# Level weights of a gated slot attention in 32-column tiles, with the placing, three products and the gate pieces moved to other engines and places

## The chip, the cores and the metric

The program runs on the 8 cores of one Trainium2 chip. Each pair of cores takes one of four batches and computes its whole attention; the last layer is split between the two cores. There is no exchange between cores. The metric is the device time of one execution, in microseconds (us), on the slowest core. Each core has a TensorE (PE in the profile, with its weight loads as PEld), a VectorE (DVE), a ScalarE (ACT), a GpSimd (POOL) and a SyncE (SP), which here issues the DMAs.

## The reference, cut to what matters

```
q = conv_silu(h @ Wq);  k = conv_silu(h @ Wk)          # short convolution of 4 taps, then silu
v = conv_silu(h @ Wv);  w = l2norm(conv_silu(h @ Ww))
g = log_sigmoid(h @ Wf1 @ Wf2);  beta = sigmoid(h @ Wb)
def step(carry, xs):                                   # over 256 time steps, 16 heads, 128 slots
    gt = exp(g_t);  bw = b_t * w_t
    Sk = Sk * gt[None, :] + k_t[:, None] * bw[None, :]
    Sv = Sv * gt[:, None] + bw[:, None] * v_t[None, :]
    a  = softmax(q_t @ Sk * SCALE)
    o_t = a @ Sv
o = rmsnorm(o) * norm_w * sigmoid(h @ Wg1 @ Wg2 + bg2)
x = layernorm(x + o @ Wo)
x = layernorm(x + experts_by_token_id(x, ctx))         # 4 experts
x = layernorm(x + mixture_of_experts(x))               # 6 experts, the best 2 of each batch
```

All of it is fp32.

## The kernel before

**Groups.** Each core treats the 16 heads in four groups of four heads, h = 0 to 3. A group's data is 1024 columns wide: 4 heads times 256 time steps, with the 128 slots or features on the partitions. The groups run one after another in `body`, and each engine has its own hand-written order; semaphores alone tie them together. A short setup stands ahead of the four groups, and the two expert layers behind them.

**The scan without a scan.** The time steps are treated by levels 1 to 8. At level l, blocks of 2^(l-1) steps meet their left neighbours, with decays and suffix products kept in `lev` (p and q of a level). So both the logits (through Sk) and the outputs (through Sv) are sums over levels.

**One group, in four parts.** (1) The *logits levels*: for each level TensorE makes the pairs (`a_level`, into bank MP), the transposes of the suffixes (`t_level`, bank TP) and the level's logits (`s_level`, bank SP). VectorE masks the pairs (`mask`) and scales the logits (`scale`), ScalarE keeps and gathers, GpSimd updates p and q and adds the levels into `s_t`. (2) The *softmax*: `s_t` is transposed, VectorE takes the maxima, ScalarE the exponentials, TensorE transposes them back, and VectorE and ScalarE copy a half each into `a_t` (semaphores `ats[0]`, `ats[1]`). I call the moment at which both halves stand T0. (3) The *weights phase*: the weight of time step j for time step t is a sum of one product per level. W0 (`bw_t` against `a_t`) gives the diagonal; for each level in `W_ORDER` GpSimd scales the probabilities (`ap_t`, line 1488), TensorE multiplies them with q of the level, and VectorE copies the elements that belong to the level into `wd_t` with a predicated copy (lines 1251 and 1263), which sets `wps`. Only then is the bank free for the level after next. Level 8 goes to `wx_t` by ScalarE. (4) The *outputs* (lines 762 and 765): `wd_t` and `wx_t` against the transposed values `vc_t`, then the norm, transposes (line 781), the gate, and the product with Wo of the group before (line 597).

**Pieces.** The projections of the next group are cut into 12 pieces, two each for w, k, q, v (0 to 7, eight matmul records of 256 columns) and for the decay and the output gate (8 to 11, four records). TensorE puts them between its own steps: pieces 1 to 5 in logits levels 1 to 5, 6 and 7 around the softmax, 8 to 11 in the weights phase. Each goes to the bank J[i % 2], from which ScalarE takes the first tap (line 871) and VectorE adds three more (line 1112, six instructions for a piece), or from which ScalarE takes the sigmoid (lines 885 and 889). A piece waits until its bank has been emptied.

**What ends a group for the next.** VectorE's `first_logits` (lines 1145 and 1150) makes `bw_t` and the diagonal logits in `s_t` for the next group. It waits for GpSimd's product with beta (line 1419) and for ScalarE's logarithms and exponentials of the norm of w. `bw_t` starts GpSimd's updates of the next group, and the squares' sums and the output norm stand behind it on VectorE.

## Time and profile before

| | before |
|---|---|
| median of 3 runs | 319.03 us (318.88 to 319.12) |
| the profiled execution, its own time | 318.02 us |
| its span on the slowest core (core 1) | 315.9 us; the 8 cores 313.2 to 315.9 |
| PE busy | 290.8 us (92%), 1984 matmul records |
| PEld busy | 253.4 us (80%) |
| DVE busy | 221.9 us (70%), 440 instructions |
| ACT busy | 192.7 us (61%), 360 instructions |
| POOL busy | 159.6 us (51%), 140 instructions |

The profiled execution took 2.1 us more than its span. A busy share is an average over the parts of a group, which have different limits. A matmul is shown as two records, and a record's duration holds its latency in the array, so the cost of a batch of matmuls is read from the distance between the starts of neighbouring batches. PEclk is the granted clock of TensorE: 1.00 is 2.4 GHz, the lower level is 1.2 GHz.

### The profile page before, as it was taken

How to read it: one execution, taken by the hardware profiler on the slowest of the kernel's cores; microseconds unless marked ns; L12 is line 12 of the kernel's file. 1: busy time of each engine (PE TensorE's matmuls, PEld its weight loads, DVE VectorE, ACT ScalarE, POOL GpSimd, SP SyncE). 2: the span in 40 equal slices, each digit the busy share in tenths (PEclk: the TensorE clock that was granted, in tenths of full speed). 3: DMA queues.
4: the chain of work that ended last, by engine and by line, in shares of the span. 5: the costliest groups of instructions: out<-in, count | busy, mean ns of one | idle time of the engine just before them, and what ended most of it. 6: DMA issues, size and time to landing. Idle time of an engine off the chain costs nothing. (4 is left out here: it accounts for less than half of the span.)

```text
span 315.9 us, 5456 instructions; the slowest of 8 cores (313.2 to 315.9 us)
## 1 busy us (share of the span) xinstructions
PE 290.8 (92%) x1984; PEld 253.4 (80%) x1984; DVE 221.9 (70%) x440; ACT 192.7 (61%) x360; POOL 159.6 (51%) x140
## 2 busy tenths in 40 slices
PE   6999899999988999999899999989989897999694
PEld 5676788988957899897789998968978697788592
DVE  1586698989838898895669989956745654546462
ACT  1388989859666994595588846954894401213060
POOL 0215299555556984174788831747899372000000
PEclk9899999999999999999999999999999899999879
DMA  7957731202111221021030000017420000000000
GB/s 174 322 106 259 238 131 64 62 11 67 35 53 50 66 70 66 11 91 33 2 133 3 0 3 0 0 39 275 115 86 2 0 2 2 0 0 0 2 1 17
DMA packets 6250, 20.46 MB, mean 65 GB/s; under 512 B 832, under 2 KB 1232, under 8 KB 5968
## 3 DMA queue, kind: packets, MB, share of 16 engines
q1 hardware_dynamic: 6224, 20.12, 20.5%
q8 instruction: 16, 0.26, 0.3%
q14 instruction: 10, 0.08, 0.1%
HBM read 19.97 MB, written 0.15 MB: 64 GB/s over the span
## 5 line engine op out<-in xcount | busy, mean ns | idle before, releaser
L1112 DVE SCALAR_TENSOR_TENSOR pre<-j,taps_t,pre 128x255 f32<-128x255 f32 (+2 forms) x192 | 77.9, 473 | 15.1 <-ACT pre L871 15.1
L508 PE MATMUL j<-x_t,wts 128*128 128x256 f32 x256 | 62.2, 387 | 4.6 <-DVE pre L1112 2.5
L508 PEld LDWEIGHTS j<-x_t,wts 128*128 128x128 f32 x256 | 47.3, 192 | 14.1 <-issue 8.5
L1488 POOL TENSOR_TENSOR ap_t<-a_t,lev 128x512 f32<-128x512 f32 x28 | 36.2, 1307 | 40.6 <-ACT a_t L1049 24.9
L1468 POOL TENSOR_TENSOR s_t<-s_t,tm_t 128x512 f32<-128x512 f32 x28 | 35.9, 1283 | 19.4 <-DVE tm_t L1196 19.1
L871 ACT ACTIVATE pre<-j,taps_t 128x256 f32<-128x256 f32 x64 | 26.7, 470 | 21.8 <-PE j L508 21.8
L1263 DVE COPY_PREDICATED wd_t<-msk,t 128x512 f32<-128x512 uint8 (+1 forms) x28 | 24.9, 890 | 17.0 <-PE t L548 7.9
L738 PEld LDWEIGHTS t<-ap_t,lev 128*128 128x128 f32 x256 | 30.4, 195 | 1.9 <-issue 1.6
L738 PE MATMUL t<-ap_t,lev 128*128 128x64 f32 x256 | 30.3, 276 | 1.2 <-DVE wd_t L1263 1.2
L667 PE MATMUL s<-am_t,rt_t 128*128 128x128 f32 x224 | 29.9, 278 | 1.4 <-issue 0.6
L667 PEld LDWEIGHTS s<-am_t,rt_t 128*128 128x128 f32 x224 | 27.2, 192 | 2.6 <-issue 1.0
L1196 DVE TENSOR_TENSOR tm_t<-s,lev 128x512 f32<-128x512 f32 x28 | 19.3, 691 | 12.9 <-PE s L667 12.9
L1501 POOL TENSOR_TENSOR sm<-sm 128x2 f32<-128x2 f32 (+1 forms) x3 | 2.0, 654 | 48.8 <-DVE sm L1314 48.8
L631 PEld LDWEIGHTS m<-pre,ap_t 128*128 128x128 f32 x192 | 24.6, 191 | 1.3 <-issue 0.5
L631 PE MATMUL m<-pre,ap_t 128*128 128x128 f32 x192 | 25.4, 275 | 0.0
L1445 POOL TENSOR_TENSOR lev<-lev 128x512 f32<-128x512 f32 x20 | 24.7, 1234 | 0.0
L1437 POOL TENSOR_TENSOR lev<-lev 128x512 f32<-128x512 f32 x20 | 22.7, 1137 | 3.5 <-ACT lev L982 3.5
L1007 ACT ACTIVATE rt_t<-t 128x512 f32<-128x512 f32 x28 | 16.4, 585 | 9.7 <-PE t L647 9.7
L1015 ACT ACTIVATE a_t<-lev 128x512 f32<-128x512 f32 x24 | 15.4, 641 | 4.2 <-POOL lev L1445 2.7
L1179 DVE TENSOR_TENSOR am_t<-m,cst 128x512 f32<-128x512 f32 x24 | 16.4, 682 | 1.0 <-PE m L631 1.0
L934 ACT ACTIVATE ap_t<-pre 128x512 f32<-128x512 f32 x24 | 15.1, 630 | 2.3 <-PE m L631 2.3
L876 ACT ACTIVATE pre<-pre 128x1024 f32<-128x1024 f32 x16 | 16.2, 1048 | 0.1
(187 smaller groups left out, 557.4 us busy)
## 6 DMA issues: line engine op xcount, KB each, us to landing
wts<-in_w_proj SPq DMA_DIRECT2D x16, 512.0 KB, 4.4
wts<-in_w_mix SPq DMA_DIRECT2D x1, 2259.0 KB, 10.1
wts<-in_w_low SPq DMA_DIRECT2D x8, 256.0 KB, 2.8
beta_b<-beta_scratch SPq DMA_DIRECT2D x4, 512.0 KB, 5.5
wo_t<-in_w_o SPq DMA_DIRECT2D x4, 512.0 KB, 5.5
pre<-in_w_ctx SPq DMA_DIRECT2D x1, 1024.0 KB, 7.0
cst<-in_consts SPq DMA_DIRECT2D x1, 576.0 KB, 10.7
og_t<-in_masks SPq DMA_DIRECT2D x1, 288.0 KB, 9.6
```

What stands on the lines that cost most here:

```text
L508: mm = nc.tensor.matmul(out, wts[:, o:o + P], x_t[:, c * T:(c + 1) * T], start=(c == 0), stop=(c == DC - 1))
L631: mm = nc.tensor.matmul(out[:, b * P:(b + 1) * P], left_stationary(keys, kl_t, b, l), right_of_batch(queries, b, l), start=True, stop=True)
L667: mm = nc.tensor.matmul(out[:, b * P:(b + 1) * P], buf(rt_t, l)[:, b * P:(b + 1) * P], buf(am_t, l)[:, b * P:(b + 1) * P], start=True, sto ...
L738: mm = nc.tensor.matmul(out[:, i * w2:(i + 1) * w2], q_of(par, l)[:, i * P:(i + 1) * P], ap[:, i * w2:(i + 1) * w2], start=True, stop=True)
L871: nc.scalar.activation(pt(par, which)[:, s * T:(s + 1) * T], J[i % 2][:, j * T:(j + 1) * T], ACT.Copy, scale=tap_col(h, s, which, TAPS - 1 ...
L1112: nc.vector.scalar_tensor_tensor(y[:, n:T], J[i % 2][:, j * T:(j + 1) * T - n], tap_col(h, s, which, TAPS - 1 - n), y[:, n:T], ALU.mult, A ...
L1196: nc.vector.tensor_tensor(compact(buf(tm_t, l), l), compact(SP_[l % 2][:, :], l), decay, ALU.mult).then_inc(sms, 1)
L1263: nc.vector.copy_predicated(right(wd_t[rows, :], l), compact(msk[rows, (l - 1) * HALF:l * HALF], l), compact(TP[k % 2][rows, :], l)).then_ ...
L1437: nc.gpsimd.tensor_tensor(halves(p_of(par, l), u)[:, :, 1, :], hp[:, :, 1, :], hp[:, :, 0, u - 1:u].to_broadcast([P, N // (2 * u), u]), AL ...
L1445: nc.gpsimd.tensor_tensor(halves(q_of(par, l), u)[:, :, 0, :], halves(qv, u)[:, :, 0, :], hp[:, :, 1, u - 1:u].to_broadcast([P, N // (2 * ...
L1468: nc.gpsimd.tensor_tensor(dst, dst, src, ALU.add).then_inc(sas, 1)
L1488: nc.gpsimd.tensor_tensor(compact(ap_t[:, k % APS * HALF:(k % APS + 1) * HALF], l), right(a_t[:, :], l), factor, ALU.mult).then_inc(aps, 1)
```

## The change

1. **W0 and levels 1 to 5 in tiles.** In a block of 128 steps these levels connect only steps inside the same 32. So TensorE computes, for each of the 32 pieces of 32 steps, a 32-row tile instead of the whole 128 rows: 32 matmuls with 32 stationary columns and 16 moving ones (32 for W0) in place of 8 matmuls with 128 stationary and 64 moving columns. The four tiles of a block go to four partition ranges of the bank. Level 1, until now a sum by a matrix of ones, takes the same form.
2. **Near weights in a tile of their own.** VectorE multiplies W0 with a small diagonal mask into the 256 columns of `ws_t`, and copies 128 columns per level into it with a predicated copy. The masks come ready-made as bytes; GpSimd's spreading of masks in the first group goes.
3. **Placing.** GpSimd copies `ws_t` into `wd_t` in four copies of 32 partitions, one behind the other. Level 6 is placed by VectorE (two copies of 32 partitions), level 7 by ScalarE.
4. **Products.** GpSimd scales 5 of the 8 probabilities, VectorE 3 (`AP_VECTOR`, the 2nd, 4th and 6th). There are 6 buffers instead of 3. The banks of the weights are TP and SP in turn (`WB`).
5. **Pieces.** The gate pieces 8 to 11 stand in logits levels 6 to 8, piece 6 behind the transposes of the logits, piece 7 behind W0. ScalarE takes the sigmoids ahead of the exponentials, with two table loads.
6. **Values and silus.** The values are transposed in the weights phase, behind the second product, and their silu and copy stand there too.

```diff
+ORDER = (0, 1, 2, 3, 4, 5, 8, 9, 10, 11, 6, 7)
+WB = [SP_[0], SP_[1], TP[0], TP[1], SP_[0], SP_[1], TP[0], TP[1], SP_[1]]
 # TensorE
-                if l < LEVELS - 2:
-                    piece(l)
-            piece(LEVELS - 2)
-            values(h, par)
+                if l < LEVELS:
+                    piece(ORDER[l])
+            piece(ORDER[LEVELS])
+            piece(ORDER[LEVELS + 1])
...
-            piece(LEVELS - 1)
-            pe.wait_ge(vcs, 2 * h + 2)
+            piece(2 * T_V)
+            pe.wait_ge(ams, 7 * h + 7)
...
+            def near_tiles(bank, stationary, moving, width):
+                for i in range(NBLK):
+                    for q in range(P // TS):
+                        n = i * (P // TS) + q
+                        mm = nc.tensor.matmul(bank[q * TS:(q + 1) * TS, i * width:(i + 1) * width],
+                                              stationary[:, n * TS:(n + 1) * TS], moving[:, n * width:(n + 1) * width],
+                                              start=True, stop=True)
+                return mm
+            pe.wait_ge(ats[0], h + 1)
+            pe.wait_ge(ats[1], h + 1)
+            near_tiles(WB[0], bw_t, a_t, TS).then_inc(w_d, 1)
+            piece(2 * T_V + 1)
             for k, l in enumerate(W_ORDER, 1):
-                pe.wait_ge(aps, 8 * h + k)
-                if k <= 2:
+                if k in AP_VECTOR:
+                    pe.wait_ge(apv, vector_products(h, k))
+                else:
+                    pe.wait_ge(aps, pool_products(h, k))
+                if k in (2, 3):
                     pe.wait_ge(mxs, 2 * h + 2)
-                else:
-                    pe.wait_ge(wps, 8 * h + k - 1)
+                elif 4 <= k <= 7:
+                    pe.wait_ge(wsl, 6 * h + k - 3)
+                elif k == 8:
+                    pe.wait_ge(wsl, 6 * h + 6)
...
+                if k == 2:
+                    values(h, par)
+                if k == 5 and not last:
+                    pe.wait_ge(vcs, 2 * h + 2)
+                    w_norms(h + 1)
 # diagonal(h + 1), second half
+                if half and h > 0:
+                    pe.wait_ge(wxs, h)
 # ahead of the outputs
-            pe.wait_ge(wps, 8 * h + 8)
+            pe.wait_ge(wps, 4 * (h + 1))
+            pe.wait_ge(w6s, 2 * (h + 1))
+            pe.wait_ge(w7s, h + 1)
 # VectorE, weights phase
+            scaled_probs(2)
+            next_weights(h, 1)
+            nc.vector.tensor_tensor(tiles(ws_t[:, :], TS), tiles(WB[0][:, 0:NBLK * TS], TS),
+                                    diag_mask.unsqueeze(1).to_broadcast([P, NBLK, TS]), ALU.mult).then_inc(wsl, 1)
+            dve_taps(dve, h + 1, nxt, 2 * T_V)
+            scaled_probs(4)
+            for k, l in enumerate(W_ORDER[:W_SMALL], 1):
+                nc.vector.copy_predicated(right(ws_t[:, :], l), compact(msk[:, (l - 1) * TR:l * TR], l),
+                                          compact(WB[k][:, 0:TR], l)).then_inc(wsl, 1)
+                if k == 2:
+                    scaled_probs(6)
+            qk_product(h + 1, nxt)
+            qk1_product(h + 1, nxt)
...
 # GpSimd, behind its products
+            pool.wait_ge(wsl, 6 * h + 6)
+            for q in range(P // TS):
+                if q:
+                    pool.wait_ge(wps, 4 * h + q)
+                nc.gpsimd.tensor_copy(tiles(wd_t[rows, :], P)[:, :, q * TS:(q + 1) * TS],
+                                      tiles(ws_t[rows, :], TS)).then_inc(wps, 1)
```

On TensorE, from the last transposes of the first group's softmax (`m<-cst,am_t`) to the outputs' start. The names are out<-in, then rows by columns and the count. Before:

```order
L701 MATMUL m<-cst,am_t 128x128 x8
L710 MATMUL s<-a_t,bw_t 128x128 x8
L512 MATMUL j<-f_t,wts 128x256 x2
L738 MATMUL t<-ap_t,lev 128x64 x8
L512 MATMUL j<-f_t,wts 128x256 x2
L738 MATMUL t<-ap_t,lev 128x64 x24
L512 MATMUL j<-g_t,wts 128x256 x4
L548 MATMUL m<-rt_t,ones_f 128x512 x2
L548 MATMUL t<-ap_t,ones_f 128x512
L733 MATMUL t<-ap_t,lev 32x32 x16
```

The same stretch of TensorE in the changed kernel:

```order
L730 MATMUL m<-cst,am_t 128x128 x8
L740 MATMUL s<-a_t,bw_t 32x32 x32
L535 MATMUL j<-x_t,wts 128x256 x4
L740 MATMUL s<-ap_t,lev 32x16 x32
L740 MATMUL t<-ap_t,lev 32x16 x32
L599 MATMUL m<-cst,pre 128x128 x8
L740 MATMUL t<-ap_t,lev 32x16 x32
L740 MATMUL s<-ap_t,lev 32x16 x32
L740 MATMUL s<-ap_t,bw_t 32x16 x32
L575 MATMUL m<-rt_t,ones_f 128x512 x2
L769 MATMUL t<-ap_t,lev 32x32 x16
```

The gate pieces (`j<-f_t`, `j<-g_t`) have left this stretch, a piece of the values' projection (`j<-x_t`) and the transposes of the values (`m<-cst,pre`) have come in, and the six products have four times as many matmuls.

On VectorE, the weights phase of the first group. Before, from the selection of the diagonal (`wd_t<-msk,s`) to `bw_t`:

```order
L1251 COPY_PREDICATED wd_t<-msk,s 128x512 x2
L1258 SCALAR_TENSOR_TENSOR sm<-sm 128x8
L1263 COPY_PREDICATED wd_t<-msk,t 128x256x2
L1263 COPY_PREDICATED wd_t<-msk,t 128x128x4
L1134 TENSOR_TENSOR tm_t<-pre 128x1024
L1263 COPY_PREDICATED wd_t<-msk,t 128x64x8
L1263 COPY_PREDICATED wd_t<-msk,t 128x32x16
L1137 TENSOR_TENSOR qk_t<-pre 128x512
L1263 COPY_PREDICATED wd_t<-msk,t 128x512
L1263 COPY_PREDICATED wd_t<-msk,t 128x16x32
L1263 COPY_PREDICATED wd_t<-msk,t 64x8x64
L1145 TENSOR_TENSOR bw_t<-pre,rt_t 128x1024
```

In the changed kernel, from the copy of the probabilities (`a_t<-m`) to the fourth of the five selections:

```order
L1264 COPY a_t<-m 128x512
L1238 TENSOR_TENSOR ap_t<-a_t,lev 128x512
L1280 TENSOR_TENSOR ws_t<-s,cst 128x256
L1149 SCALAR_TENSOR_TENSOR pre<-j,taps_t,pre 128x255 x2
L1149 SCALAR_TENSOR_TENSOR pre<-j,taps_t,pre 128x254 x2
L1149 SCALAR_TENSOR_TENSOR pre<-j,taps_t,pre 128x253 x2
L1238 TENSOR_TENSOR ap_t<-a_t,lev 128x512
L1291 COPY_PREDICATED ws_t<-msk,s 128x64x2
L1291 COPY_PREDICATED ws_t<-msk,t 128x32x4
L1238 TENSOR_TENSOR ap_t<-a_t,lev 128x512
L1291 COPY_PREDICATED ws_t<-msk,t 128x16x8
L1291 COPY_PREDICATED ws_t<-msk,s 128x8x16
```

The products (`ap_t<-a_t,lev`) are new, and the selections are 128 columns wide instead of 512 (the four shapes are levels 2 to 5). Behind these rows stand the selection of level 1, both products of q and k (`tm_t<-pre`, `qk_t<-pre`), the two copies that place level 6, six taps of piece 7, the sum of the exponentials and `bw_t`. Before, the taps of pieces 6 and 7 and the sum of the exponentials all stood ahead of the first selection.

## Rows read from the trace of the kernel before

**Rows 1.** Windows, core 1: PE, PEld, DVE, ACT, POOL busy us (count), PEclk, DMA, GB/s.

```profile
134.00:155.00 21.00, 19.66 (x162) 16.40 (x163) 14.94 (x23) 15.58 (x22) 13.70 (x10) 1.00 0.17 51
223.00:241.00 18.00, 16.58 (x132) 14.91 (x132) 10.64 (x16) 15.53 (x30) 18.00 (x17) 1.00 0.28 89
246.00:252.00 6.00, 4.96 (x26) 3.97 (x25) 4.37 (x9) 2.77 (x9) 1.86 (x2) 0.81 0.00 0
```

**Rows 2.** Timeline of TensorE, second group: start, duration (us), line, operation, count, [idle].

```profile
133.97 2.02 PE L710 MATMUL s<-a_t,bw_t 128*128 128x128 f32 x16
135.83 1.03 PE L512 MATMUL j<-f_t,wts 128*128 128x256 f32 x4
136.69 1.90 PE L738 MATMUL t<-ap_t,lev 128*128 128x64 f32 x16
...
141.65 3.76 PE L738 MATMUL t<-ap_t,lev 128*128 128x64 f32 x32 [0.41 <-DVE wd_t L1263]
...
148.74 1.02 PE L548 MATMUL t<-ap_t,ones_f 128*128 128x512 f32 x2
149.69 0.70 PE L733 MATMUL t<-ap_t,lev 128*32 128x32 f32 x32
151.32 1.12 PE L733 MATMUL t<-ap_t,lev 128*64 128x64 f32 x16 [0.93 <-DVE wd_t L1263]
...
155.08 0.61 PE L762 MATMUL m<-vc_t,wd_t 128*128 128x128 f32 x4
...
161.22 1.89 PE L508 MATMUL j<-x_t,wts 128*128 128x256 f32 x8
162.94 1.04 PE L781 MATMUL s<-cst,am_t 128*128 128x128 f32 x8
```

**Rows 3.** Timeline of the other engines, second group.

```profile
131.38 2.18 ACT L1046 ACTIVATE am_t<-t,sm 128x128 f32<-128x128 f32 x8 [0.44 <-DVE sm L1224]
138.82 1.34 DVE L1251 COPY_PREDICATED wd_t<-msk,s 128x512 f32<-128x512 uint8 x2
145.49 1.27 POOL L1488 TENSOR_TENSOR ap_t<-a_t,lev 128x512 f32<-128x512 f32 x1 [0.51 <-PE t L738]
146.14 1.17 DVE L1137 TENSOR_TENSOR qk_t<-pre 128x512 f32<-128x512 f32 x1
151.08 2.35 POOL L1419 TENSOR_TENSOR pre<-pre,beta_b 128x1024 f32<-128x1024 f32 x1
155.30 1.23 DVE L1145 TENSOR_TENSOR bw_t<-pre,rt_t 128x1024 f32<-128x1024 f32 x1 [2.03 <-ACT rt_t L918]
166.84 2.42 DVE L1112 SCALAR_TENSOR_TENSOR pre<-j,taps_t,pre 128x255 f32<-128x255 f32 x6
```

**Rows 4.** Instructions of one line, all groups: duration ns min/median/max, first and last start, forms.

```profile
L733 PE MATMUL t<-ap_t,lev x192: 189/196/241, 89.5 to 263.3; 128*32 128x32 f32 x128, 128*64 128x64 f32 x64
...
L1263 DVE COPY_PREDICATED wd_t<-msk,t x28: 708/730/1316, 80.0 to 263.6; 128x512 f32<-128x512 uint8 x24, 64x512 f32<-64x512 uint8 x4
```

**Rows 5.** Timeline: setup, the first group's W0 and end, the third group's.

```profile
33.81 0.68 DVE L1137 TENSOR_TENSOR qk_t<-pre 128x512 f32<-128x512 f32 x1
...
73.77 1.47 PE L710 MATMUL s<-a_t,bw_t 128*128 128x128 f32 x11
...
96.44 1.29 DVE L1150 TENSOR_TENSOR s_t<-s,bw_t 128x512 f32<-128x512 f32 x2
...
100.75 1.16 PE L781 MATMUL s<-cst,am_t 128*128 128x128 f32 x8 [1.29 <-DVE am_t L1282]
...
196.02 2.02 PE L710 MATMUL s<-a_t,bw_t 128*128 128x128 f32 x16
...
223.27 1.04 PE L781 MATMUL s<-cst,am_t 128*128 128x128 f32 x8
```

**Rows 6.** Timeline of the last group's weights phase.

```profile
250.14 3.95 POOL L1488 TENSOR_TENSOR ap_t<-a_t,lev 128x512 f32<-128x512 f32 x3 [5.54 <-ACT a_t L1049]
...
265.40 0.68 PE L762 MATMUL m<-vc_t,wd_t 128*128 128x128 f32 x4 [0.78 <-ACT wx_t L1055]
```

217 lines of the change are left out of this document (105 added, 112 removed).

## The prediction, made before the changed kernel ran

> **What bounds the kernel now.** I read the windows first, then the timeline of one group, then the places where a group hands over to the next. In the second group's weights phase TensorE is busy 19.66 of 21 us, at the full clock, while VectorE has 14.94 and GpSimd 13.70 [rows 1]. So TensorE's own work sets the length there, and its two visible stalls are short: 0.41 and 0.93 us, both for VectorE's predicated copies [rows 2]. It is otherwise in the last group, which has no pieces to put between: in the stretch 223 to 241 GpSimd is busy all 18.00 us, and the outputs start at 265.40, 15.3 us after GpSimd's first product at 250.14 [rows 1, 6]. At the hand-over the first group's next transposes wait 1.29 us for VectorE (100.75), the third group's come without a wait (223.27) [rows 5]. So a faster weights phase is worth its full gain only until VectorE or GpSimd is late at the hand-over.
>
> **TensorE's products.** Costs are distances between starts. W0 takes 1.86 us (133.97 to 135.83), a level's product 1.86 (3.76 for two, 1.90 for one), level 1 as a sum 0.95 (148.74 to 149.69) [rows 2]. The six batches cost 1.86 + 4 x 1.8 + 0.95 = 10.0 us for a group. The new form has 64 records of 32 stationary columns each. Its nearest row is level 6, which has this form already, in 32 records: 0.70 us, of which about 0.2 is the last one's latency, so 0.5 us, or 16 ns a record [rows 2, 4]. That gives 1.0 us a batch, 6.0 for six. From below: level 6 uses two of the four column ranges in turn, the new batches use all four; if four run beside each other a batch costs 0.5. From above: the records of 64 columns (level 7) cost (1.12 - 0.22)/16 = 56 ns, which would be 3.6 us a batch. I take 1.0, since level 6 has the same stationary width; half as many moving columns in five of six batches I count at nothing.
>
> The Trainium skill (TensorEngine Tiling (Array Packing), Performance Considerations) puts a fixed overhead of about 60 cycles on each matmul; by that page, at 2.4 GHz, 32 matmuls cost an estimated 0.8 us a batch and the small moving side buys nothing. The trace does not contradict it: 16 matmuls of level 6 took 0.5 us. By it the six batches would be 4.8 us instead of 6.0, and the forecast lower by at most 1.2 us in the groups in which TensorE is last.
>
> **The softmax, second group.** A gate piece costs 0.86 us, a projection piece 1.72, the transposes of the values about 0.9 (half of W0's 16 records) [rows 2]. Into the stretch before the logits' transposes come four gate pieces (3.4), out go piece 6 and the values (2.6): +0.8 on TensorE, partly in places where level 8 waited for VectorE. ScalarE gets more: two table loads and four sigmoids ahead of the exponentials, which I work out to start 1.2 us later than 131.38 [rows 3], and the first tap of piece 6 (0.8 us) now stands between the exponentials and the copy of `a_t`, so T0 comes at about 136.1 where W0 started at 133.97 [rows 2]. **The softmax part gets 2.1 us longer**, and TensorE has about 1.2 us of nothing ahead of W0.
>
> **The weights phase from T0.** TensorE: W0 1.0, piece 7 to 2.7, levels 2 and 3 to 4.7, values to 5.6, level 4 to 6.6, level 5 (VectorE's second product is there at 6.3, below) to 7.6, level 1 to 8.6, the norm of w (four records of 512 columns, 1.7) to 10.3, level 6 0.5, level 7 0.95, level 8 0.95: 12.7; then the diagonal 1.7, its second half behind ScalarE's copy of level 8, which the first half hides: **14.4 for the outputs' start**, against 21.1 from W0's start before (133.97 to 155.08). So in the second group the outputs come at 150.5 instead of 155.08. If the five batches with 16 moving columns cost half, it is still 13.5, since then level 5 waits for its product.
>
> GpSimd hides behind that. Five products of 1.3 (3.95 for three [rows 6]) with VectorE's products between them end at 7.6; the near selections are there at about 9.1; four placing copies of 32 partitions x 256 columns are not in the trace. From below a quarter of a 256-column operation, 0.3 each, from above 0.65 (half of 1.27 [rows 3]), with hand-overs 1.4 to 3.0 in all: they end at 10.5 to 12.1, ahead of 14.4. If they were 1 us each, they would be late by less than 1 us. The product with beta behind them (2.35 [rows 3]) ends by 14.5; VectorE wants it at about 15.8.
>
> **VectorE** is the one that gets late. Busy time from the copied probabilities to the diagonal logits' end was 14.94 in the window and 2.5 behind it (1.23 + 1.29 [rows 3, 5]): 17.4 us. Out go the selections, 1.34 [rows 3] + 5 x 0.73 + 2 x 1.31 [rows 4] less overlap: 7.2. In come the diagonal's 256 columns 0.4, three selections of a quarter of the width at 0.25, two fine ones at 0.37, two copies for level 6 at 0.4 (2.7 together), three products at 0.6, and two taps that stood before T0 (0.7): 15.4 us.
>
> To this come waits for GpSimd. The row that shows them: the product of q and k of 512 columns took 0.68 us in the setup, with GpSimd idle [rows 5], and 1.17 at 146.14, when GpSimd's product ran from 145.49 to 146.76 [rows 3]; 146.76 + 0.6 is where it ended. VectorE's three new products read two operands from SBUF as that one does, and each meets GpSimd's row of products: a wait of 0 to 1.3 us each, 3 together, and about 0.4 at the placing. **VectorE ends at T0 + 18.8.** From below, without any wait, T0 + 15.8 (beta's and ScalarE's waits included).
>
> The Trainium skill (SBUF — State Buffer, Who interferes with whom) says that a VectorE instruction with two SBUF inputs and a GpSimd instruction that reads SBUF exclude each other for the whole instruction, whichever comes first. The trace agrees with it in the pair just given. It speaks against this change: a product moved to VectorE doesn't run beside GpSimd's, so eight products take about 5 x 1.3 + 3 x 0.6 = 8.3 us instead of the 6.5 that two free engines would need.
>
> **The hand-over.** In the first group the transposes of the outputs came 3.0 us after the diagonal logits' end (97.73 to 100.75 [rows 5]): two sums, the norm's chain and the first scaling. So VectorE allows them at T0 + 21.8. TensorE arrives 7.86 us after the outputs' start in a group with a product with Wo and a next piece (155.08 to 162.94 [rows 2]), at T0 + 22.3. In the third group, which has no next piece, that is 1.7 less, 20.6; in the first, which has no product with Wo (7.86 less 1.72 for the piece and 2.7 for the outputs leaves 3.4 for it), 18.9.
> - First group: ScalarE is also rid of a silu and two table loads in its levels, so T0 comes only 1.3 us behind the old start of W0 (73.77), at 75.1; transposes at 96.9 instead of 100.75 [rows 5]: **3.9 us**.
> - Second group: 136.1 + 22.3 = 158.4 instead of 162.94: **4.5 us**, VectorE half a microsecond ahead of TensorE.
> - Third group: as the second, 62.05 us later (W0 at 133.97 and 196.02), so T0 at 198.2 without the gains before it, transposes at 220.0 instead of 223.27 [rows 5]; but the last group's levels hang on GpSimd (18.00 of 18 us [rows 1]), whose chain starts with `bw_t` at T0 + 17.5, about 3 us earlier than before: **2.8 us**.
> - Last group: T0 stays at about 250.0 [rows 6]. GpSimd's and VectorE's products in turn end at 258.3, level 8 at 259.4, placing and ScalarE's copy at 260.3: outputs at 260.4 instead of 265.40: **5.0 us**.
>
> What stands behind is the same. The spreading of masks, which goes, stood in GpSimd's idle time but for some tenths. Sum: 3.9 + 4.5 + 2.8 + 5.0 = 16.2 us. The profiled execution took 318.02, which gives 301.8; the median of the runs is 1.0 higher than it, so **302.8 us**.
>
> **Rivals.**
> - *VectorE doesn't wait, or four tiles overlap.* Without waits VectorE allows the transposes at T0 + 18.8: 2.9 us more in the first group, up to 0.9 in the second (TensorE at 21.4 if the small batches cost half), 1.2 in the third, and about 1.5 in the last, whose products then follow faster: 6.5, 296.5 us.
> - *The clock.* In 246 to 252 the granted clock was 0.81 [rows 1]: about 2.3 of these 6 us at 1.2 GHz (0.19 x 6 / 0.5), after TensorE had had little to do in the last group's softmax. With piece 7 moved behind W0 the other groups' softmax has a hole of the same kind. Such a stretch costs 1.1 us of work, one twice as long 2.3; in each of the first three groups that is up to 6 us, if nothing hides it, so 304 to 309, 306 us.
> - *Slower: tiles one after another.* If the column ranges don't overlap, a record costs 31 ns and a batch 2.0. The place is TensorE in the weights phase, with 384 such records a group, 0.38 us for each ns. The second group's gain of 4.5 is used up at 16 + 4.5/0.38 = 28 ns. At 31 ns the outputs come at T0 + 20.4, the second and third group lose 1.4 each, the first gains 0.9, and the last, whose batches then outlast GpSimd's products, nothing: 1.9 lost, 320.9 us. At 56 ns, level 7's rate, it would be 9.6 us more a group, 359. For it: 56 ns for 64 columns against 16 for 32 looks like an overlap that hangs on the pattern, and no row shows 64 such records in a row or 16 moving columns. Against: level 6 reached 16 ns in all four groups with two ranges, and four can hardly be worse.
>
> **How the numbers follow.** The forecast 0.57, no waits or fast tiles 0.20, the clock 0.16, tiles in turn 0.05 (with the 56 ns in it), and 0.02 for a run of small mishaps that leaves no difference. Around the forecast I see 299 to 306. The range of 8 in 10 takes in most of the fast case and of the clock: 295.5 to 309.5. What can be told from no change is 0.2%, 0.6 us. The first three cases are all below 318.4: faster 0.93, same 0.02, slower 0.05.
>
> **What will show it.** Right: a batch of 64 records in about 1.0 us plus latency; outputs 13 to 15 us after W0's start; W0 later after the softmax by 2 us; VectorE's products at 0.7 to 1.9 us where GpSimd's run; TensorE waiting for VectorE or ScalarE, not the reverse, at the hand-over. Wrong: batches of 2 us and more; the placing copies as the releaser of the outputs; a clock of half in the weights phases; the exponentials late by more than 2 us because of the table loads.

## The result, and the profile after

The changed kernel is slower. Its undisturbed runs took 323.73 and 325.28 us against a median of 319.03 for the kernel before, a ratio of 1.0167 (95% interval 1.0123 to 1.0211). Forecast were 302.8 us, faster with a chance of 0.93, and a range from 295.5 to 309.5. The sign was wrong, and the faster of the two runs lies 14 us above the range. (Two more runs of 340 us fell into a state in which one half of the chip has a lower clock, whatever the kernel; they are left out here and below.)

The profiled execution took 325.28 us, its span 323.5 us on the slowest core, core 4. The cores lie between 312.4 and 323.5; before, they lay between 313.2 and 315.9. From the page of the changed kernel: engines, two DMA queues, one load with its KB and us to landing.

```profile
PE 282.8 (87%) x3192; PEld 238.0 (74%) x3192; DVE 217.6 (67%) x448; ACT 198.5 (61%) x367; POOL 155.1 (48%) x136
...
q8 instruction: 25, 0.41, 0.5%
...
wts<-in_w_mix SPq DMA_DIRECT2D x1, 2259.0 KB, 11.2
```

TensorE has 3192 matmul records instead of 1984, and a queue named "instruction" moved 25 packets, 16 before. Windows of core 4 over the weights phases of the four groups (columns as in [rows 1]):

```profile
70.00:92.00 22.00, 19.21 (x476) 13.71 (x475) 13.46 (x26) 16.96 (x29) 11.36 (x11) 0.84 0.15 49
134.00:156.00 22.00, 16.71 (x473) 11.40 (x471) 12.90 (x26) 15.03 (x27) 13.55 (x11) 0.92 0.08 27
194.00:222.00 28.00, 19.32 (x470) 13.82 (x468) 12.62 (x26) 16.54 (x29) 11.63 (x10) 0.76 0.25 90
247.00:265.00 18.00, 12.86 (x256) 11.36 (x256) 12.69 (x18) 7.41 (x17) 11.81 (x10) 0.73 0.01 2
```

In [rows 1] the second group had TensorE busy 19.66 of 21 us at a clock of 1.00. Now it is busy 16.71 of 22, at a clock of 0.92; the third group's clock is 0.76 and the last one's 0.73, and no other engine is full either. What ends the idle time stands in the timeline of TensorE, core 4, second group, which answers to [rows 2]:

```profile
137.61 0.75 PE L740 MATMUL s<-a_t,bw_t 128*32 128x32 f32 x64 [0.98 <-ACT a_t L1074]
138.29 1.99 PE L535 MATMUL j<-x_t,wts 128*128 128x256 f32 x8
140.22 0.37 PE L740 MATMUL s<-ap_t,lev 128*32 128x16 f32 x20
141.28 0.56 PE L740 MATMUL s<-ap_t,lev 128*32 128x16 f32 x44 [0.70 <-issue]
141.77 0.73 PE L740 MATMUL t<-ap_t,lev 128*32 128x16 f32 x64
142.43 1.09 PE L599 MATMUL m<-cst,pre 128*128 128x128 f32 x8
143.45 0.30 PE L740 MATMUL t<-ap_t,lev 128*32 128x16 f32 x11
145.21 0.64 PE L740 MATMUL t<-ap_t,lev 128*32 128x16 f32 x53 [1.46 <-issue]
145.71 0.73 PE L740 MATMUL s<-ap_t,lev 128*32 128x16 f32 x64
146.30 0.27 PE L740 MATMUL s<-ap_t,bw_t 128*32 128x16 f32 x10
148.61 0.64 PE L740 MATMUL s<-ap_t,bw_t 128*32 128x16 f32 x54 [2.04 <-issue]
149.19 3.50 PE L575 MATMUL m<-rt_t,ones_f 128*128 128x512 f32 x4
...
155.42 1.98 PE L575 MATMUL s<-tm_t,ones_f 128*128 128x512 f32 x4
157.23 0.61 PE L799 MATMUL m<-vc_t,wd_t 128*128 128x128 f32 x4
```

TensorE stops in the middle of a product, on `issue`, where it waits for no engine. Count the records between two stops: 44 + 64 + 8 + 11 = 127, and 53 + 64 + 10 = 127. Every matmul record has a weight load beside it (x3192 both), and between the stops of 141.28 and 145.21 the trace has 127 matmul records, 127 loads and 2 semaphore waits of TensorE: a stop comes every 256 instructions. The DMA records of the instruction queue show the other side: each packet is 16,384 bytes, 64 bytes for each of 256 instructions. Start and duration (us) of its packets on core 4:

```
138.55 1.31 | 143.06 0.96 | 146.37 0.95 | 149.65 1.00 | 158.93 0.96   second group
206.99 1.45 | 214.08 0.97 | 217.60 1.41                               third group
```

The stops ended at 141.28, 145.21 and 148.61, that is 1.42, 1.19 and 1.29 us after the transfers of 138.55, 143.06 and 146.37 were over. The third group shows the worst of it, and its row for the norm of w shows the other loss, 3.78 us for four records that take 1.98 at the full clock:

```profile
206.09 1.09 PE L599 MATMUL m<-cst,pre 128*128 128x128 f32 x8
207.11 0.31 PE L740 MATMUL t<-ap_t,lev 128*32 128x16 f32 x15
209.80 0.60 PE L740 MATMUL t<-ap_t,lev 128*32 128x16 f32 x49 [2.37 <-issue]
210.28 0.72 PE L740 MATMUL s<-ap_t,lev 128*32 128x16 f32 x64
210.87 0.38 PE L740 MATMUL s<-ap_t,bw_t 128*32 128x16 f32 x14
216.47 0.93 PE L740 MATMUL s<-ap_t,bw_t 128*32 128x16 f32 x50 [5.23 <-issue]
217.33 3.78 PE L575 MATMUL m<-rt_t,ones_f 128*128 128x512 f32 x4
```

The other engines do about what was forecast. Groups by line, core 4 (products on GpSimd and VectorE, placing copies):

```profile
L1514 POOL TENSOR_TENSOR ap_t<-a_t,lev 128x512 f32<-128x512 f32 x16 | 25.7, 1627 | 27.4 <-ACT a_t L1074 26.8
...
L1523 POOL COPY wd_t<-ws_t 32x256 f32<-32x256 f32 x16 | 9.9, 617 | 18.9 <-DVE ws_t L1291 18.2
...
L1238 DVE TENSOR_TENSOR ap_t<-a_t,lev 128x512 f32<-128x512 f32 x12 | 13.5, 1128 | 4.8 <-ACT a_t L1074 4.8
```

The whole budget, as means over the 8 cores of the profiled execution, read from each core's timeline. "Ahead" is from the last outputs' transposes (or the start) to W0, "phase" from W0 to the outputs' start, "behind" from there to the outputs' transposes; four groups each. "Issue" is TensorE's idle time on `issue` in the phases, "low" the time between 30 and 285 us with the clock at 1.2 GHz.

| kernel | ahead | phase | behind | issue | low | mean span |
|---|---|---|---|---|---|---|
| before | 72.8, 33.2, 33.1, 26.0 | 21.1, 21.1, 21.1, 15.7 | 5.9, 7.9, 6.1, 6.2 | 0 | 1.7 | 314.5 |
| after | 75.1, 35.8, 35.7, 26.8 | 17.1, 19.0, 23.7, 14.1 | 6.5, 7.9, 6.5, 6.2 | 14.3 | 29.8 | 318.8 |
| wide | 75.7, 36.6, 35.7, 26.7 | 22.0, 22.2, 21.1, 23.1 | 6.5, 7.9, 6.5, 6.4 | 0 | 31.4 | 334.4 |
| loads late | 75.5, 36.0, 35.7, 26.7 | 16.2, 17.3, 19.7, 14.6 | 6.5, 7.9, 6.4, 6.8 | 9.1 | 24.6 | 313.3 |
| warm-ups | 75.2, 36.0, 35.7, 28.1 | 15.7, 16.2, 21.0, 16.3 | 6.2, 7.9, 6.5, 6.2 | 10.0 | 11.1 | 315.3 |
| tiles of 64 | 75.3, 38.0, 35.8, 27.3 | 15.7, 15.9, 16.9, 17.7 | 8.5, 8.5, 8.4, 6.2 | 0.8 | 25.6 | 318.4 |
| late + warm-ups | 75.6, 35.8, 35.7, 27.1 | 15.8, 15.2, 15.4, 16.1 | 6.1, 7.9, 6.5, 6.2 | 5.3 | 1.3 | 307.4 |
| the same, 3 groups | 75.1, 35.8, 35.7, 26.7 | 15.7, 15.1, 15.4, 15.1 | 6.1, 7.9, 6.5, 6.4 | 7.3 | 12.1 | 305.9 |
| the same, tiles of 64 | 75.3, 37.8, 35.8, 27.1 | 15.7, 15.7, 15.7, 18.4 | 8.5, 8.5, 8.5, 6.2 | 0 | 24.8 | 317.5 |
| late + softmax warm | 75.0, 36.0, 35.7, 26.9 | 15.5, 15.3, 15.7, 14.8 | 6.1, 7.9, 6.5, 6.4 | 7.8 | 5.5 | 306.1 |
| the same, GpSimd alone | 75.0, 37.0, 35.7, 26.8 | 15.3, 15.6, 15.5, 14.0 | 7.4, 7.9, 7.0, 6.6 | 7.4 | 5.9 | 308.0 |
| the same, norm early | 74.6, 37.1, 35.8, 27.7 | 15.5, 15.3, 15.4, 15.0 | 7.9, 8.0, 7.6, 6.2 | 7.4 | 9.8 | 310.6 |

### The profile page after: what moved, and what is told of

Read it like the earlier page. It is cut to its first block and busy times, and to the rows that moved or that the text cites. A ratio compares the mean times of both kernels' runs of the same rounds, so it can differ in the third digit from the quotient of the medians.

```text
span 323.5 us, 7888 instructions; the slowest of 8 cores (312.4 to 323.5 us)
## 1 busy us (share of the span) xinstructions
PE 282.8 (87%) x3192; PEld 238.0 (74%) x3192; DVE 217.6 (67%) x448; ACT 198.5 (61%) x367; POOL 155.1 (48%) x136
## 5 line engine op out<-in xcount | busy, mean ns | idle before, releaser
L1149 DVE SCALAR_TENSOR_TENSOR pre<-j,taps_t,pre 128x255 f32<-128x255 f32 (+2 forms) x192 | 77.5, 473 | 16.2 <-ACT pre L908 16.1
L535 PE MATMUL j<-x_t,wts 128*128 128x256 f32 x256 | 65.9, 404 | 4.1 <-DVE pre L1149 2.2
L535 PEld LDWEIGHTS j<-x_t,wts 128*128 128x128 f32 x256 | 49.8, 203 | 14.4 <-issue 7.9
L1495 POOL TENSOR_TENSOR s_t<-s_t,tm_t 128x512 f32<-128x512 f32 x28 | 35.8, 1279 | 26.1 <-DVE tm_t L1233 25.8
L1514 POOL TENSOR_TENSOR ap_t<-a_t,lev 128x512 f32<-128x512 f32 x16 | 25.7, 1627 | 27.4 <-ACT a_t L1074 26.8
L908 ACT ACTIVATE pre<-j,taps_t 128x256 f32<-128x256 f32 x64 | 26.9, 477 | 13.9 <-PE j L535 13.9
L1032 ACT ACTIVATE rt_t<-t 128x512 f32<-128x512 f32 x28 | 16.4, 585 | 15.2 <-PE t L676 15.2
L660 PEld LDWEIGHTS m<-pre,ap_t 128*128 128x128 f32 x192 | 24.6, 191 | 1.3 <-ACT ap_t L959 0.2
L1472 POOL TENSOR_TENSOR lev<-lev 128x512 f32<-128x512 f32 x20 | 24.6, 1228 | 0.0
L1447 POOL TENSOR_TENSOR pre<-pre,beta_b 128x1024 f32<-128x1024 f32 x4 | 9.4, 2360 | 22.7 <-ACT rt_t L932 22.4
L1523 POOL COPY wd_t<-ws_t 32x256 f32<-32x256 f32 x16 | 9.9, 617 | 18.9 <-DVE ws_t L1291 18.2
L1040 ACT ACTIVATE a_t<-lev 128x512 f32<-128x512 f32 x24 | 15.3, 637 | 4.5 <-POOL lev L1472 3.4
L959 ACT ACTIVATE ap_t<-pre 128x512 f32<-128x512 f32 x24 | 15.1, 631 | 3.8 <-PE m L660 3.8
L1238 DVE TENSOR_TENSOR ap_t<-a_t,lev 128x512 f32<-128x512 f32 x12 | 13.5, 1128 | 4.8 <-ACT a_t L1074 4.8
## 6 DMA issues: line engine op xcount, KB each, us to landing
wts<-in_w_mix SPq DMA_DIRECT2D x1, 2259.0 KB, 11.2
```

What stands on the lines that cost most here:

```text
L535: mm = nc.tensor.matmul(out, wts[:, o:o + P], x_t[:, c * T:(c + 1) * T], start=(c == 0), stop=(c == DC - 1))
L660: mm = nc.tensor.matmul(out[:, b * P:(b + 1) * P], left_stationary(keys, kl_t, b, l), right_of_batch(queries, b, l), start=True, stop=True)
L908: nc.scalar.activation(pt(par, which)[:, s * T:(s + 1) * T], J[i % 2][:, j * T:(j + 1) * T], ACT.Copy, scale=tap_col(h, s, which, TAPS - 1 ...
L1032: nc.scalar.activation(buf(rt_t, l), TP[l % 2][:, :], ACT.Copy).then_inc(rts, 1)
L1149: nc.vector.scalar_tensor_tensor(y[:, n:T], J[i % 2][:, j * T:(j + 1) * T - n], tap_col(h, s, which, TAPS - 1 - n), y[:, n:T], ALU.mult, A ...
L1472: nc.gpsimd.tensor_tensor(halves(q_of(par, l), u)[:, :, 0, :], halves(qv, u)[:, :, 0, :], hp[:, :, 1, u - 1:u].to_broadcast([P, N // (2 * ...
```

## The experiments

My first theory after the result had two causes. (A) Instruction supply: blocks of 256 instructions come too late for batches that use up half a block in 0.6 us. (B) The clock: TensorE's idle time ahead of W0 (0.98 us) and at the stops brings it down to 1.2 GHz. The rivals were that the small matmuls themselves are dear, and that (B) is all of it.

**Wide batches.** The near products as 8 matmuls of 128 stationary and 64 moving columns, all else as changed. It leaves the near weights wrong, so its output isn't the reference's.

```diff
-                    for q in range(P // TS):
-                        n = i * (P // TS) + q
-                        mm = nc.tensor.matmul(bank[q * TS:(q + 1) * TS, i * width:(i + 1) * width],
-                                              stationary[:, n * TS:(n + 1) * TS], moving[:, n * width:(n + 1) * width],
+                    mm = nc.tensor.matmul(bank[:, i * w:(i + 1) * w], stationary[:, i * P:(i + 1) * P],
+                                          moving[:, i * o:i * o + w],
```

> The changed kernel, with one edit: each of the six near batches (W0 and levels 1 to 5) is again 8 matmuls of 128 stationary and 64 moving columns instead of 32 of 32 and 16 (or 32); the weights that are selected from them are then other elements, the work behind is the same. TensorE's near batches drop from 128 instructions to 32 each. Theory A (TensorE's instructions run out: they come in blocks of 16 KB = 256 instructions, and a block of tiles is used up sooner than the next arrives): no wait 'issue' above 0.5 us in the weights phases (0.4 to 6 us in the changed kernel), the batches cost 1.8 instead of 0.6, so W0 to outputs in the second group 13.3 + 7 = about 20 us on a core without a clock drop, and the same on every core within 0.5; total near 318 to 323. Theory B (the stalls are waits for other engines which the profile does not show, such as GpSimd's products): they stay.

Measured: ratio 1.0554 (1.0513 to 1.0594); the profiled execution lay above the others (343.94 us for 335.6 to 337.6), so its row in the table is an upper value. As theory A had it, there is no stop on `issue` in any phase of any core. The time it gave, 318 to 323, was missed by some 14 us: it had no term for the low clock and set the second group's phase at 20 us, where it took 21.3 to 23.0 on the eight cores instead of the same within 0.5. A batch cost 1.7 us at the full clock, and W0 3.14 at half of it (core 3):

```profile
142.67 3.35 PE L740 MATMUL s<-a_t,bw_t 128*128 128x64 f32 x16 [0.98 <-ACT a_t L1073]
145.81 3.73 PE L535 MATMUL j<-x_t,wts 128*128 128x256 f32 x8
...
153.97 1.90 PE L740 MATMUL t<-ap_t,lev 128*128 128x64 f32 x16
155.70 1.95 PE L740 MATMUL s<-ap_t,lev 128*128 128x64 f32 x16
```

Two things follow. The stops go with the number of instructions, not with the order of the work. And the tiles are worth having: the four phases are 88.4 us with wide batches, 73.9 with tiles, stops included. The low clock stays (31.4 us) though the stops are gone. In 21 of the 24 phases of the first three groups a stretch of it starts between 0.2 us before and 2.2 us behind W0, behind the hole of 0.98 us which both kernels have and the kernel before has not (0.03 us). The hole is part of the cause at most: the tiles of 64 below have it too, and there the clock fell at W0 in 2 of 24.

**Loads late.** In the changed kernel, the weights of the values' projection and of the expert layers are loaded only once level 8's weights have been copied.

```diff
                     sp.wait_ge(proj, PIECES * (h + 1) + kind_done(which))
+                    if which == T_V:
+                        sp.wait_ge(wxs, h + 1)
...
                 sp.wait_ge(sgd, 4 * G)
+                sp.wait_ge(wxs, h + 1)
```

> The changed kernel, with two loads held back until ScalarE has copied level 8: the weights of the values' projection (512 KB, first two groups) and those of the last layer (2259 KB, third group). Theory A with contention (a block of instructions stands behind the packets of these loads): the third group's stall of 4.5 to 6.4 us falls to about 2, as in the first group, the second group's by some tenths; 3 to 5 us less on the slowest core. Theory A without contention: the stalls keep their lengths, and so does the time, within 0.5%.

Measured: ratio 0.9953 (0.9911 to 0.9996), 2.1% or 6.8 us below the changed kernel, for an expected 3 to 5. The third group's issue time fell from 7.2 to 3.4 us on average and its phase from 23.7 to 19.7. Core 7, third group:

```profile
207.35 0.93 PE L743 MATMUL s<-ap_t,bw_t 128*32 128x16 f32 x50 [2.28 <-issue]
```

So the 5.23 us were the ordinary fetch plus waiting behind a load of 2259 KB, which was issued at 204.9 and landed 11.2 us later: in the changed kernel the packet needed at 210.87 started only at 214.08, while on core 1 of this run the packets followed each other at 202.46 and 206.35.

**Warm-ups.** Matmuls that nothing reads, one behind every other transpose of the softmax, four ahead of W0, and in the last group three ahead of every level's product. The added waits see to it that the bank they write to is free.

```diff
+            if last:
+                pe.wait_ge(wo_a, G - 2)
+            else:
+                pe.wait_ge(sgd, 4 * (h + 2))
             for i in range(NBLK):
+                if i % 2:
+                    keep_warm(1, out=J[1])
...
+            keep_warm(4, out=J[1])
             pe.wait_ge(ats[0], h + 1)
...
+                if last:
+                    keep_warm(3, out=J[1])
```

> The changed kernel, with matmuls that only keep TensorE busy: one before every second transpose of the probabilities, four before W0, and three before each level in the last group's weights phase, all into a free bank. Theory C (the lower clock comes from TensorE's holes in the softmax and the last group): the stretches at 1.2 GHz right behind W0 and in the last group go (3.4 us each in some groups and 10 us in the last), 1.7 us less for each and 3 to 4 in the last; those that begin in a stall of instructions stay. In sum 4 to 6 us less on the slowest core. If the clock falls because of the stalls alone, nothing changes or it gets slower by 1 us.

Measured: ratio 1.0033 (1.0006 to 1.0061), 1.3% below the changed kernel. The low time fell from 29.8 to 11.1 us, the first two phases by 1.4 and 2.8 us, with issue time there of 2.1 and 2.2 us (2.1 and 3.3 before the edit). So (B) is real, about 4 us by itself, net of what the matmuls cost: the last group gets 1.3 us longer ahead of W0 and 2.2 in its phase, where they stand in the way of its products and cost more than the clock gives back.

**Tiles of 64 steps.** `TS = 64` for W0 and levels 1 to 6: half the instructions for each batch, the whole result computed.

> The changed kernel with tiles of 64 columns instead of 32, level 6 among the near ones: a batch is 16 matmuls with 64 stationary and 32 moving columns, 64 instructions instead of 128; the near tile is 512 columns wide, the selections 256, GpSimd places with two copies of 64 partitions. The whole result is computed. Theory A: a block of 256 instructions lasts four batches of about 0.95 us (two column ranges side by side, 29 ns a record), so the stalls go nearly away or are under 1 us; W0 to outputs about 15 us in the second group without a clock drop; total 308 to 313. If a 64-column record costs 56 ns as level 7's, a batch is 1.8 and the total is at the old kernel's, 316 to 320.

Measured: ratio 1.0189 (1.015 to 1.0228), median 324.48 us, the same as the changed kernel and above both expected ranges (308 to 313, and 316 to 320 with dear records). A batch cost 0.95 us and the stops are gone, but for 1.2 to 1.8 us on four cores in the third group, and the phase is 15.7 us in 18 of the first three groups' 24 cases. The theory was right on the supply; the gain is given back at the hand-over, where it had no term. "Behind" is 8.5 us instead of 6.5, 7.9 and 6.5 in the first three groups, the next "ahead" 2.2 us longer in the second group (0.1 and 0.5 behind it), and the last phase 17.7 us, with the clock low.

**Late loads and warm-ups together.**

> The later loads (of the run that held the weights of the next values' projection and of the expert layers until level 8 was copied) and the warm-up matmuls (softmax, ahead of W0, and three for each level of the last group) together. Theory: two costs of their own, instruction supply (fewer blocks late once the loads are out of the weights phase) and the clock. Then the two gains add: 324.5 less 6.8 (317.7) and less 4.4 (320.1) gives 313.3 us, ratio 0.982; stalls at `issue` of 1 to 3 us in groups one and two and 3 to 4 in group three, half-clock stretches only behind the stall of the third group and in the last softmax. Rival: both edits shorten the same wait (the clock falls only because the stalls make TensorE idle), then the sum is no better than the better of the two, 317 us.

Measured: ratio 0.9756 (0.9707 to 0.9805), median 311.34 us, the first version clearly ahead of the kernel before. The two gains (6.8 and 4.3 us) add, as expected: both edits together win 13.1 us, and the 2.0 us above the sum are within the intervals. What is left in its second group, core 7, is one stop, and the window over this phase shows the clock held:

```profile
141.34 0.54 PE L749 MATMUL s<-ap_t,lev 128*32 128x16 f32 x43
143.15 0.37 PE L749 MATMUL s<-ap_t,lev 128*32 128x16 f32 x21 [1.26 <-issue]
```

```profile
132.00:154.00 22.00, 20.59 (x518) 16.28 (x518) 17.64 (x33) 17.95 (x32) 15.73 (x12) 1.00 0.10 29
```

**The same, warm-ups in the first three groups only.**

> As the run with later loads and warm-ups, but no warm-up matmul in the last group. In the run with warm-ups alone the last group's softmax took 6.2 to 7.4 us (5.1 without) and its weights phase 15.6 to 16.8 (13.7 to 14.7 without), though the clock was higher. Theory: in the last group GpSimd and VectorE set the pace and TensorE's lower clock is hidden, so the warm-ups only delay: 2.5 to 3 us less than the run with warm-ups everywhere, about 310.5. Rival (the clock counts there): the last group's weights phase gets longer by half of its half-clock stretch, the time 1 to 3 us above that run.

Measured: ratio 0.9721 (0.9651 to 0.9791), median 310.78 us. The expected number came out, but the interval overlaps the one above, so nothing is shown on the last group in total. Its phase is 1.0 us shorter on average. The low clock is not hidden there, though: on the four cores on which it ended within 8 us of W0 the phase took 13.7 to 14.2 us, on the four on which it went on or came back 15.3 to 16.6.

**The same with tiles of 64.**

> As the run with later loads and warm-ups in three groups, but W0 and levels 1 to 6 in tiles of 64 steps (half the instructions, level 6 among them, the whole result computed). No stalls at `issue`. The theory that instruction supply is what is left to win: 15.7 us from W0 to the outputs in all four groups instead of 14.5 to 20. But in the run with these tiles alone the transposes came 8.5 us after the outputs' start (6.5, 7.9, 6.5 with 32), as VectorE, whose last selection waits for the products, came later. So each group gives 1.3 + 1 to 2 us back in the second half of the group and wins 0 to 4 us in stalls: about 314 us, that is slower than the 32-step tiles by up to 4 us in the two first groups and faster in the third. Rival (only stalls count): 305 to 308 us.

Measured: ratio 1.0071 (1.0044 to 1.0098), median 321.35 us, 7 more than expected. 15.7 us in all 24 phases and no stop at all, and still 10 us slower than with tiles of 32. First group's norm of w, level 6 and hand-over, core 0:

```profile
84.64 1.98 PE L578 MATMUL m<-rt_t,ones_f 128*128 128x512 f32 x4
86.55 1.12 PE L747 MATMUL t<-ap_t,lev 128*64 128x32 f32 x32
...
99.85 1.94 PE L826 MATMUL s<-cst,am_t 128*128 128x128 f32 x8 [3.91 <-DVE am_t L1325]
101.58 1.82 PE L663 MATMUL m<-pre,ap_t 128*128 128x128 f32 x8
```

VectorE's last selection waits for the last near product, and some 12 us of its work stand between that and these transposes. With these tiles the last near product is level 6, which stands behind the norm of w (1.9 us): the selection ended 12.5 us behind W0, where it ended 8.6 to 9.9 us behind it in the first three groups of the run with softmax warm-ups below. That place costs about as much as the five batches before it, each 0.3 us longer. So TensorE waits 3.91 us, and the transposes and the pairs behind it take twice their usual 0.9 us each, at the lower clock. The last phase, without warm-ups here, had the clock low for 17 to 20 us. So instruction supply isn't all that is to be won; the rival of 305 to 308 us fell.

**Rate.** In the changed kernel, 16 near batches back to back (2048 instructions) in the place of the 12 warm-up matmuls behind the last product with Wo. They wait for nothing, and no load is under way.

> In place of the 12 warm-up matmuls behind the last product with Wo stand 16 batches of the near form back to back (32 matmuls each of 32 stationary and 16 moving columns, 128 instructions a batch, 2048 in all, or 8 blocks of 16 KB), which nothing reads and which wait for nothing. Theory of instruction supply: 16 x 0.62 = 9.9 us if the instructions are there; but each block of 256 is used up in 1.25 us while the trace showed a block's transfer at 0.9 to 1.4 us and the stall ending about 1.2 us behind it, so TensorE should stop at `issue` at nearly every block, with a block every 1.8 to 2.5 us: 14 to 20 us for the whole. Rival (the stalls belong to the semaphores or the mixture of work in the weights phase): 10 to 10.5 us without a stall.

One execution. Measured: 281.10 to 308.36, 27.3 us, longer than either theory had it (26.2 to 27.3 on the eight cores). Timeline of TensorE, core 5:

```profile
281.10 1.64 PE L828 MATMUL t<-a_t,bw_t 128*32 128x16 f32 x172
284.70 1.27 PE L828 MATMUL t<-a_t,bw_t 128*32 128x16 f32 x128 [1.96 <-issue]
288.15 1.91 PE L828 MATMUL t<-a_t,bw_t 128*32 128x16 f32 x128 [2.19 <-issue]
291.60 1.91 PE L828 MATMUL t<-a_t,bw_t 128*32 128x16 f32 x128 [1.55 <-issue]
295.61 1.91 PE L828 MATMUL t<-a_t,bw_t 128*32 128x16 f32 x128 [2.10 <-issue]
299.33 1.91 PE L828 MATMUL t<-a_t,bw_t 128*32 128x16 f32 x128 [1.82 <-issue]
```

A stop at every 128th record exactly. The packets of the instruction queue on the same core (start, duration):

```
285.74 0.90 | 289.19 0.92 | 292.75 1.35 | 296.91 0.92 | 300.42 1.12
```

A transfer starts 1.0 to 1.3 us after the first instruction of a block ran (284.70 to 285.74, 288.15 to 289.19), takes 0.9 to 1.35 us, and the next block runs 1.5 us after it ends (286.64 to 288.15). The sum, 3.45 to 4.0 us, is the distance from block to block, on all eight cores. At the full clock a block of small matmuls lasts 1.27 us, at the lower one 1.91; the distance is the same with either. This is the experiment that shows (A) by itself.

**Warm-ups in the softmax only, all four groups.**

> As the run with later loads and warm-ups everywhere (311.3 us), but the last group keeps only those of its softmax; the three per level go. They took 0.7 to 0.85 us of TensorE ahead of each product, and that group's weights phase was 15.9 to 16.5 us, while without any warm-up it was 13.7 to 14.2 on the four cores whose clock had recovered and 15.3 to 16.6 on those with a half-clock stretch inside it. Theory: with the clock held in the softmax and nothing between the products 13.5 us there, so about 2.3 us less: 309 us, ratio 0.968. Rival: the clock falls again in the idle time between the last group's products, 15 us and 310.5.

Measured: ratio 0.9751 (0.9713 to 0.979), median 310.82 us. The three warm versions are one result within their intervals. The last phase fell to 14.8 us, not to 13.5: it now has 2.3 us of stops, 0.2 with the warm-up matmuls between the products, which by their length may have given the blocks time to come, and the clock falls again 8 to 11 us behind W0. The rival was right.

**GpSimd scales all eight.**

> As the run with warm-ups in the softmax alone, but GpSimd scales all eight probabilities and VectorE none. Theory (the two engines exclude each other, so that VectorE's products save little): with both at work a GpSimd product took 1.63 us and a VectorE one 1.1; by itself GpSimd takes 1.3 each, 10.4 us for eight against 8.2 for five. The eighth product then comes 2.2 us later, at T0 + 10.4, which TensorE, at level 8 only 12.3 us behind W0, does not feel in the first three groups; the last group, which GpSimd paces, is 2 us longer, the hand-over in the first group 0.3 to 0.6 shorter: 310 to 311 us, 1 to 2 above its neighbour. Rival (VectorE's products are real relief): placing comes late in every group and 2 us are lost four times, 316 us.

Measured: ratio 0.9797 (0.9765 to 0.9829), median 313.12 us, 2.3 above its neighbour, with intervals that overlap, so the loss in total is not shown.

```profile
L1526 POOL TENSOR_TENSOR ap_t<-a_t,lev 128x512 f32<-128x512 f32 x28 | 37.3, 1361 | 26.7 <-ACT a_t L1084 26.7
```

A product of GpSimd takes 1361 ns by itself and 1627 beside VectorE's; VectorE's takes 1128, where the one in [rows 5] with GpSimd idle took 0.68 us. Eight by one engine are 10.9 us, five beside three 8.1. So the three products are worth 2.8 us to GpSimd and cost VectorE 3.4. Where the loss was expected, there is none: the last phase got shorter (14.0). "Behind" in the first group got longer instead of shorter (7.4 for 6.1), with 1 us more ahead of the second group. On core 0 the eighth product ended at 86.87 and the product of q and k on VectorE took 1.76 us (0.88 in its neighbour), so VectorE's chain to the hand-over was late.

**The norm of w one batch earlier.**

```diff
-                if k == 5 and not last:
+                if k == 4 and not last:
```

> As the run with warm-ups in the softmax alone, but the four records of 512 columns for the norm of w (1.8 us, 8 instructions) stand behind the fourth product instead of the fifth. Theory of instruction supply: a block of 256 instructions takes no less than 3.5 us from one to the next (rate run), and the third to fifth products are 384 instructions in 2 us; long work between the fourth and the fifth lets the next block arrive, so of the 1.0 to 2.3 us stall per group about half goes: 0.5 us a group, about 1.5 us in all, 307.5. Rival: in the last group there is no such work, and in the first three the stall only moves to another batch, since the number of instructions and the time between the softmax and level 6 stay the same: no difference.

Measured: ratio 0.9895 (0.9866 to 0.9924), median 315.97 us, 5 above its neighbour and wrong on both theories. The issue time stayed (7.4 for 7.8), as the rival had it. But the last near product came 2 us later behind the norm, and VectorE's chain with it (first group, core 0):

```profile
99.42 1.62 PE L828 MATMUL s<-cst,am_t 128*128 128x128 f32 x8 [3.29 <-DVE am_t L1332]
100.84 1.91 PE L663 MATMUL m<-pre,ap_t 128*128 128x128 f32 x8
```

It is the picture of the tiles of 64 once more: a last selection late by the norm of w, a hole of 3 to 4 us on TensorE, and pairs at the lower clock behind it.

## Why the prediction was wrong

**The step that failed: "TensorE: W0 1.0, piece 7 to 2.7, ... 12.7; then the diagonal 1.7".** The sum has a duration for each instruction and nothing for bringing it there. The phases were to take 14.4 three times and 10.4 us, 53.6 in all; they took 73.9 on average over the cores. That is 20.3 us more; the mean span missed its forecast by 20.5 (4.3 us longer instead of 16.2 shorter) and the median of the runs by 22. 14.3 us of the 20.3 are issue time. From W0 to the norm of w a group has 6 x 64 + 16 matmul records, 3.1 blocks. At 3.5 to 4.0 us a block that is 11 to 12.5 us, where the forecast let them pass in 8.6. The signs were on the page of before, where 1984 records with as many loads are 15.5 blocks:

```profile
q8 instruction: 16, 0.26, 0.3%
```

Those 16 packets, 0.26 MB in 316 us, are nothing as a mean share; it is the peak in the weights phase that counts. The Trainium skill (Advanced Engine Details and Errata, ISA Cache) has the line of the cache as 16 KB, 256 instructions, and only two of them; the trace agrees in both, with packets of 16,384 bytes, stops 256 instructions apart, and a fetch that starts only after the newest block has begun to run. The same section gives TensorE 128 KB; the rate run never had more than the next block under way, and the measurement decides. I had taken from the Trainium skill (TensorEngine Tiling (Array Packing), Performance Considerations) that small matmuls carry a fixed overhead, and weighed that against level 6. Level 6's 0.5 us is right as the rate of a batch; as 64 instructions by themselves it could not show the supply.

**The term "I take 1.0" for a batch** was too high: 0.6 to 0.7 us (77.06 to 77.75 for W0, 81.36 to 81.95 for a level). The 0.8 us estimated from the Trainium skill (TensorEngine Tiling (Array Packing), Performance Considerations) is above it too, and the measurement decides. The slower rival, tiles in turn at 31 ns, fell with it, at 10 ns. The supply of instructions lies beyond each engine's work, and none of the rivals held it.

**The clock as a rival** with 0.16 and at most 6 us was seen in kind and mis-sized, and its sign, half the clock in the weights phases, came. The time at 1.2 GHz rose from 1.7 to 29.8 us a core, in every group; its stretches start around W0 and at the stops of (A). Warm-ups alone won 4.3 us, wide batches without stops kept 31.4 us of it. How much of the 20.3 us is (A) and how much (B) isn't parted exactly: the 14.3 us are idle time, the rest is mostly work at half the clock, and both edits together win 13.1 us and leave 5.3 us of idle time. That each lengthens the other's holes is argued, not shown.

**The last group**, "outputs at 260.4 instead of 265.40", was to have a phase of 10.4 us and had 14.1. The step on GpSimd and VectorE was right: on core 3 GpSimd's last product ended 8.0 us behind W0 (254.49 to 262.51) and VectorE's 8.6, for a forecast of 8.3. The sum took TensorE as hidden behind them, with nothing for a low clock and a stop, and there it was last: the values' transposes took 1.97 us instead of 0.9, the batches 0.8 to 0.9 each, and level 7 was cut in two by a stop:

```profile
258.81 1.97 PE L599 MATMUL m<-cst,pre 128*128 128x128 f32 x8
...
263.74 0.56 PE L774 MATMUL t<-ap_t,lev 128*64 128x64 f32 x6
265.68 0.74 PE L774 MATMUL t<-ap_t,lev 128*64 128x64 f32 x10 [1.38 <-issue]
266.35 1.16 PE L778 MATMUL s<-ap_t,lev 128*128 128x128 f32 x8
268.29 0.68 PE L799 MATMUL m<-vc_t,wd_t 128*128 128x128 f32 x4 [0.78 <-ACT wx_t L1093]
```

The shortest last phase of any run was 12.9 us, with the clock held and 1.4 us of stops (GpSimd alone, core 0). So, by an estimate, of the 3.7 us some 1 (12.9 - 1.4 - 10.4) belongs to neither cause. The placing took 2.95 us in the second group (149.88, core 4), the upper end of its range, and never decided.

**Ahead of W0** the forecast had 1.3, 2.1, 2.1 and 0 us more; measured 2.3, 2.6, 2.6 and 0.8. The mechanism is the one given (T0 late because of the sigmoids and the first tap), with 1 us more in the first group. There the transposes of the logits start at 67.4 to 71.3 us (67.4 to 69.4 before); the spread is there already when the levels start, at 36.5 to 40.4 us (37.0 to 39.0), and from those transposes to W0 it is 1.3 us more, as forecast. What causes the spread I did not test.

**Right:** VectorE's products at 0.69, 1.81 and 1.07 us beside GpSimd's and the exclusion as their cause (1361 against 1627 ns on GpSimd, tested); the hand-over in the second group 7.9 us behind the outputs for a forecast of 7.86; VectorE as the one that gets late at the hand-over, 1.90 us in the first group (core 0) and 3 to 4 us with the tiles of 64 and the early norm.

**The slowest core** made it worse: the stops and the fall of the clock hit the cores unequally, a spread of 11.1 us instead of 2.7. The mean span rose by 4.3 us, the slowest by 7.6. A sum made on one core's trace says nothing of that. Why the cores differ is open.

## What to carry over

Count the instructions before cutting matmuls into smaller ones: on this kernel TensorE got 256 instructions (128 matmul records with their loads) every 3.4 to 4.3 us and no faster once it had run out of them, so a stretch in which they last 1.3 us must be short, or be followed by long matmuls, and no large load should run beside it. A hole on TensorE can be paid twice, when work at 1.2 GHz follows; warm-up matmuls in the softmax and moving the loads of two kinds of weights turned a loss of 1.7% into a gain of 2.4 to 2.8%. And where the last small product releases the other engine's chain to the next group, nothing that can wait should stand ahead of it: moving 1.8 us of harmless work there cost 5 us.

## What was unexpected of the hardware

- TensorE's instructions come in blocks of 256 (16,384 bytes), matmuls, weight loads and semaphore waits counted alike. In the rate run a fetch began 1.0 to 1.3 us after the block before it had started; with 0.9 to 1.35 us for the transfer and 1.5 us behind it, blocks followed at 3.45 to 4.0 us.
- Beside a load of 2259 KB one fetch started 7.1 us after the one before it, and TensorE stopped for 5.23 us.
- 32 stationary and 16 moving columns in four column ranges cost 10 ns a record (0.6 us for 64), against 16 ns with two ranges at level 6 and 30 ns (0.95 us for 32 records) for tiles of 64 columns.
- In the three kernels with warm-ups and late loads the time at the low clock was 1.3, 12.1 and 5.5 us, and the total the same within the intervals: warm-up matmuls between the products of the last group cost about what the clock gave back there.
